# Re-ordering the end of the middle stage: picks of batch 6, a bank for the last logits, the place of scatters and of the first row loads

### Which function is being tuned?

```python
h = h + _L0_attn_ref(_layernorm(h, axis=-1), ...)
h = h + _L0_ffn_ref(_layernorm(h, axis=-1), ...)
# inside the second:
logits = xf @ w_g
topv, topi = jax.lax.top_k(logits, TOP_K)
...
mask = jax.nn.one_hot(jnp.swapaxes(topi, 0, 1), N_EXP, dtype=jnp.int32)
rank = jnp.cumsum(mask.reshape(TOP_K * N, N_EXP), axis=0).reshape(TOP_K, N, N_EXP) - 1
mask = mask * (rank < capacity)
...
exp_batches = jnp.einsum('nec,nd->ecd', sec_mask, xf)
h = jax.nn.gelu(jnp.einsum('ecd,edh->ech', exp_batches, c_fc), approximate=False)
exp_out = jnp.einsum('ech,ehd->ecd', h, c_proj)
out = jnp.einsum('nec,ecd->nd', cb, exp_out)
```

### Which lines change?

In VectorE's order, `picks` of batch 6 moves from the middle of step 7 to behind `stats3(7)` and `shift3(7)`, with `weights` and `slots` of batch 6 after it; `ranks` and `gate_exp` of batch 6 move to step 8 on TensorE and ScalarE. The logits and ranks of the last group use the bank `B_KV` instead of `B_R`, and wait for that bank's last reader instead of the slots of batch 6. GpSimd issues the second scatters of group 2 ahead of `rstd3(7)` instead of behind it. The sync engine issues the first two row loads of the expert stage at the end of the middle stage, once the scatters have landed and the last readers of the memory they fill are done.

```diff
+def expert_rows(s):
+    th = CTN // 2
+    return s["shared"][0:CT, 0:2 * th * ROW].rearrange("p (h t d) -> p h t d", h=2, t=th)
+
+def load_rows(sp, s, n):
+    xd = s["xd"][0:SLOTS, :].rearrange("(s t p) d -> s p t d", t=CTN // 2, p=CT)
+    sp.dma_start(expert_rows(s)[:, n % 2, :, :], xd[n]).then_inc(s["expert_phase"][f"xe_loaded{n % 2}"], 16)
...
+    LATE = len(GROUPS) - 1
+    def r_bank(i):
+        return B_KV if i == LATE else B_R
...   sync, middle stage
             sp.wait_ge(g["acc_filled"], START + 16 * (NT + 1))
+            sp.wait_ge(g["kv_mm"], START + NT)
+            sp.wait_ge(g["klog_mm"], START + NT)
+            sp.wait_ge(g["sw_first"], 16 * NT)
+            sp.wait_ge(g["sw_second"], 16 * NT)
+            for h in range(2):
+                load_rows(sp, s, h)
...   gpsimd
+                if b == B - 1:
+                    scatter(2, 1, range(tiles_before(2), tiles_before(3)))
                 rstd3(b)
-            scatter(2, 1, range(tiles_before(2), tiles_before(3)))
...   tensor, gate_logits
-                done = sum(1 for x in GROUPS if x[-1] < b)
-                pe.wait_ge(g["ranks_read"], START + done)
+                if b == GROUPS[LATE][0]:
+                    pe.wait_ge(g["keys_done"], START + NT)
+                else:
+                    done = sum(1 for x in GROUPS if x[-1] < b)
+                    pe.wait_ge(g["ranks_read"], START + done)
+                bank = r_bank(next(i for i, x in enumerate(GROUPS) if b in x))
...   tensor, end of a step
-                if prev and group_of(b - 1) is not None:
+                if b == B:
+                    ranks(LATE - 1)
+                    ranks(LATE)
+                elif prev and b < B - 1 and group_of(b - 1) is not None:
                     ranks(group_of(b - 1))
...   scalar
-                if prev and group_of(b - 1) is not None:
+                if b == B:
+                    gate_exp(LATE - 1)
+                    gate_exp(LATE)
+                elif prev and b < B - 1 and group_of(b - 1) is not None:
                     gate_exp(group_of(b - 1))
...   vector
-                if prev:
+                if prev and b < B:
                     shift3(b - 1)
...
-                if prev and group_of(b - 1) is not None:
+                if prev and b != B - 1 and group_of(b - 1) is not None:
                     picks(group_of(b - 1))
...
                     stats3(b)
+                if b == B - 1:
+                    shift3(b)
+                    picks(LATE - 1)
                 if prev and group_of(b - 1) is not None:
                     i = group_of(b - 1)
                     weights(i)
...   sync, expert stage
             for n in range(STEPS):
-                rows_in(n)
+                if n >= 2:
+                    rows_in(n)
```

More of the change, by code:

```diff
@@ L1252, in gate_logits @@
                     for c in range(DC):
-                        last = nc.tensor.matmul(ps[:, B_R, n * E:(n + 1) * E], XT[:, j, c, :], WG[:, c, :], start=(c == 0), stop=(c == DC - 1))
+                        last = nc.tensor.matmul(ps[:, bank, n * E:(n + 1) * E], XT[:, j, c, :], WG[:, c, :], start=(c == 0), stop=(c == DC - 1))
                 last.then_inc(g["logit_mm"], 1)
             def ranks(i):
-                nt = TPB * len(GROUPS[i])
+                nt, bank = TPB * len(GROUPS[i]), r_bank(i)
                 w = nt * TOPK * E
                 pe.wait_ge(g["picks_done"], START + i + 1)
-                nc.tensor.matmul(ps[:, B_R, R_RANK:R_RANK + w], striB[:], OHB[:, 0:nt, :, :].rearrange("p t k e -> p (t k e)"), start=True, stop=False)
-                nc.tensor.matmul(ps[:, B_R, R_RANK:R_RANK + w], onesB[:], CUMB[:, 0:nt, :, :].rearrange("p t k e -> p (t k e)"), start=False, stop=True)
-                nc.tensor.matmul(ps[:, B_R, R_TOT:R_TOT + E], onesB[:], CUMB[:, nt, 0, :], start=True, stop=True).then_inc(g["rank_mm"], 1)
+                nc.tensor.matmul(ps[:, bank, R_RANK:R_RANK + w], striB[:], OHB[:, 0:nt, :, :].rearrange("p t k e -> p (t k e)"), start=True, stop=False)
+                nc.tensor.matmul(ps[:, bank, R_RANK:R_RANK + w], onesB[:], CUMB[:, 0:nt, :, :].rearrange("p t k e -> p (t k e)"), start=False, stop=True)
+                nc.tensor.matmul(ps[:, bank, R_TOT:R_TOT + E], onesB[:], CUMB[:, nt, 0, :], start=True, stop=True).then_inc(g["rank_mm"], 1)
             for b in range(-1, B + 1):
@@ L1491, in picks @@
                 dve.wait_ge(g["logit_mm"], START + GROUPS[i][-1] + 1)
-                ch.link(nc.vector.tensor_copy(lg.rearrange("p t e -> p (t e)"), ps[:, B_R, t0 * E:(t0 + nt) * E]))
+                ch.link(nc.vector.tensor_copy(lg.rearrange("p t e -> p (t e)"), ps[:, r_bank(i), t0 * E:(t0 + nt) * E]))
                 for k in range(TOPK):
@@ L1524, in slots @@
                 w = nt * TOPK * E
-                inc = ps[:, B_R, R_RANK:R_RANK + w].rearrange("p (t k e) -> p t k e", k=TOPK, e=E)
+                inc = ps[:, r_bank(i), R_RANK:R_RANK + w].rearrange("p (t k e) -> p t k e", k=TOPK, e=E)
                 rk, at, ko = RK[:, 0:nt, :, :], AT[:, 0:nt, :, :], KO[:, 0:nt, :, :]
@@ L1529, in slots @@
                 dve.wait_ge(g["rank_mm"], START + i + 1)
-                ch.link(nc.vector.tensor_copy(TOT[:], ps[:, B_R, R_TOT:R_TOT + E]))
+                ch.link(nc.vector.tensor_copy(TOT[:], ps[:, r_bank(i), R_TOT:R_TOT + E]))
                 nc.vector.tensor_copy(rk[:, :, 0, :], inc[:, :, 0, :])
@@ L1647, in expert_phase @@
     PAIRS = ((0, 0), (0, 1), (1, 0))
-    xd = s["xd"][0:SLOTS, :].rearrange("(s t p) d -> s p t d", t=TH, p=CT)
     FCB = (2, 3, 4, 7)
@@ L1672, in rows_in @@
                     sp.wait_ge(g["meta_done"], START + n - 1)
-                sp.dma_start(XE[:, n % 2, :, :], xd[n]).then_inc(g[f"xe_loaded{n % 2}"], 16)
+                load_rows(sp, s, n)
             def weights_raw(x, which):
```

### What does the profiler show before the change?

How to read it: one execution, slowest core, us unless ns; L and a number is a source line. 1 busy time by engine, 2 the same in 40 slices (tenths; PEclk the granted TensorE clock), 3 DMA queues, 4 the chain that set the end, 5 groups by cost and what they waited for, 6 DMA issues and landing times. The chain is left out here.

```text
span 1485.2 us, 19305 instructions
## 1 busy us (share of the span) xinstructions
PE 1273.1 (86%) x7198; PEld 900.5 (61%) x7198; DVE 779.6 (52%) x1935; ACT 511.4 (34%) x1121; POOL 248.0 (17%) x248
## 2 busy tenths in 40 slices
PE   5885789999999999999749989895179999999991
PEld 3663455656565665656433545453069999999991
DVE  2786354747474656566372554545245545555530
ACT  1111234343333333343203434332043544534520
POOL 2000010101010111111120002221402323323332
PEclk9896779999999999999978999897579999999996
DMA  3163000003000300000014001110234344444324
GB/s 82 26 196 78 0 2 0 1 1 96 8 1 1 104 1 1 1 1 1 0 67 209 12 21 40 37 44 33 76 82 93 71 105 85 88 106 78 80 26 103
DMA packets 57724, 76.39 MB, mean 51 GB/s; under 512 B 11360, under 2 KB 51552, under 8 KB 57056
## 3 DMA queue, kind: packets, MB, share of 16 engines
q1 hardware_dynamic: 44080, 57.94, 13.1%
q0 software_dynamic: 11904, 15.31, 6.1%
q10 hardware_dynamic: 1648, 1.90, 0.4%
HBM read 49.62 MB, written 28.66 MB: 53 GB/s over the span
## 5 line engine op out<-in xcount | busy, mean ns | idle before, releaser
L1706 POOL DMA_INDIRECT mixed_rows<-shared,token_of x64 | 105.4, 1648 | 295.5 <-DMA mixed_rows<-shared,token_of 184.6
L869 DVE TENSOR_REDUCE neg_max<-banks 128x8 f32<-128x1024 f32 x64 | 78.2, 1222 | 132.1 <-PE banks L572 132.1
L1746 PE MATMUL banks<-w_proj_hi,gelu_hi 128*120 128x256 f32 x512 | 145.0, 283 | 2.0 <-DVE shared L1800 2.0
L1746 PE MATMUL banks<-w_proj_hi,gelu_lo 128*120 128x256 f32 x512 | 144.1, 281 | 0.0
L1746 PE MATMUL banks<-w_proj_lo,gelu_hi 128*120 128x256 f32 x512 | 143.6, 280 | 0.0
L1834 DVE TENSOR_TENSOR gelu_lo<-gelu_raw,gelu_hi 128x480 fp32r<-128x480 f32 x128 | 84.3, 659 | 88.5 <-ACT gelu_hi L1783 88.5
L1781 ACT ACTIVATE gelu_raw<-banks 128x480 f32<-128x480 f32 x128 | 71.4, 558 | 168.8 <-issue 160.8
L630 PE MATMUL banks<-h1T,w 128*128 128x512 f32 x256 | 126.8, 627 | 0.5 <-ACT h1T L776 0.5
L641 PE MATMUL banks<-w,ff1T 128*128 128x256 f32 x512 | 121.4, 385 | 0.8 <-ACT ff1T L782 0.8
L641 PEld LDWEIGHTS banks<-w,ff1T 128*128 128x128 f32 x512 | 94.6, 190 | 17.7 <-issue 4.6
L1731 PE MATMUL banks<-x_expertT_hi,w_fc_hi 128*128 128x480 f32 x256 | 98.6, 385 | 5.4 <-issue 5.4
(11 more groups left out here) (236 smaller groups left out, 2320.4 us busy)
## 6 DMA issues: line engine op xcount, KB each, us to landing
w<-in_L_txt_W SPq DMA_DIRECT2D x8, 1024.0 KB, 8.5
w_raw<-in_L_ffn_c_fc SPq DMA_DIRECT2D x8, 1024.0 KB, 7.0
w_raw<-in_L_ffn_c_proj SPq DMA_DIRECT2D x8, 1024.0 KB, 7.7
dispatched<-zero_rows SPq DMA_DIRECT2D x4, 1950.0 KB, 12.5
shared<-dispatched SPq DMA_DIRECT2D x16, 487.5 KB, 4.8
mixed_rows<-hidden SPq DMA_DIRECT2D x24, 128.0 KB, 1.8
tok_x<-in_x SPq DMA_DIRECT2D x8, 256.0 KB, 3.6
out<-mixed_rows SPq DMA_DIRECT2D x2, 768.0 KB, 7.6
```

The costliest lines, as they stand in the source:

```text
L869: ch.link(nc.vector.tensor_reduce(out=NM[:], in_=ps[:, BA:BA + 2, :].rearrange("p b (i l) -> p (b i) l", i=4), op=ALU.max, axis=AX.X, nega ...
L1706: pool.indirect_dma_start(out=s["acc"], out_offset=bass.IndirectOffsetOnAxis(ap=TI[:, n % RING, t:t + 1], axis=0), in_=YO[:, n % 2, t, :], ...
L1746: last = nc.tensor.matmul(ps[0:CT, 5 + t % 2, 0:D], GH[x][:, h, m, t * CT:(t + 1) * CT], PJ[e % 2][y][:, m, :], start=((m, x, y) == (0, 0, ...
```

### What were the times without the change?

| | |
|---|---|
| median of 3 runs | 1487.52 us (1484.97 to 1487.78) |
| profiled execution | 1487.18 us, span 1485.2 us |
| TensorE busy | 1273.1 us, 86% of the span |
| VectorE busy | 779.6 us, 52% |
| ScalarE busy | 511.4 us, 34% |
| GpSimd busy | 248.0 us, 17% |
| TensorE from 1060 to 1080 us | not busy, granted clock 0.50 |

### Faster or slower?

The edit saved 0.85% of the run time.

| | before | after |
|---|---|---|
| median | 1487.55 us (1484.97 to 1487.78) | 1474.39 us (1473.05 to 1475.95) |
| profiled execution, span | 1487.18 us, 1485.2 us | 1475.95 us, 1473.8 us |

The ratio is 0.9915, with a 95% interval of 0.9902 to 0.9928: 0.85% faster, 12.6 us by the ratio (10.7 to 14.6). The predicted time was 1477.0 us, range 1473.0 to 1482.0.

The account below looks back on a forecast made before the run. It took a serial chain of statistics, logits, picks, scatters, stage close and first row loads as the bound; 6.2 us plus 3.9 us gave 10.1 us, perhaps half a microsecond more: 1477.0 us, 8 times in 10 between 1473.0 and 1482.0.

Parts of the forecast that it names:

- Loads issued in place: Middle stage's close: of 6.1 us from last scatter's end to first row load, all but 2.2 us landing overlapped, saving 3.9 us.
- Picks and scatters: GpSimd's scatter queue at the middle stage's end: batch 7's six scatters end near 1063.4 instead of 1069.6, 6.2 us.
- The shift was expected 5.6 us earlier: VectorE: with batch 6's picks and slots off its path, batch 7's shift comes about 5.6 us earlier, near 1038.9.
- half a microsecond more: TensorE ahead of the last key sum: a shorter wait may give half a microsecond beyond the 10.1 us sum.
- The slower outcome: GpSimd: group 2's early scatters stretch, hold back the last rstd, early loads gain nothing: about 1492 us; slower, chance 0.03.

### Why was the prediction right, and which term was too small?

**Main cause.** The end of the middle stage is one serial chain, and the change shortened it in three places. From a mark that no part of the change shifts (VectorE's last key maximum of batch 7) to TensorE's first expert transpose, the kernel before took 52.11 us and the changed one 39.88 us. That is 12.23 us; the median fell by 13.2 us, from 1487.55 to 1474.39 (the interval of the ratio covers 10.7 to 14.6 us). The re-ordering of picks and scatters brought the last scatter 7.61 us forward, and the row loads issued in place brought 4.50 us more; the load itself gave 0.12. The rest, 404.7 us before and 404.6 us after, didn't change.

**Loads issued in place: 3.9 us predicted, 4.5 measured.** The prediction said that they would overlap the close of the stage, all but the landing of the last scatter. That was right, and with the loads alone put back into the expert stage the first transpose came 4.48 us later (1478.26 us in all, against 1485.96 us of the kernel before beside it). It was small by 0.6 us because the landing was taken as GpSimd's wait of 2.2 us between two groups of scatters. The sync engine's load starts 1.58 us after the last scatter's end (1063.02 to 1064.60 us), and 1.79 and 1.63 us after it in the two other kernels with early loads. For one DMA issued from GpSimd, the Trainium skill, page "DMA: Bandwidth & Descriptors", section "Anatomy of one DMA — SWDGE (gpsimd) path", gives a fixed cost of about 2.0 us, most of it the receipt of the write. The trace agrees in size: the profile has a median of 2.5 us from the issue of such a scatter to its landing, in which the moving of its data is counted too. From the start of the last scatter to the load it is 2.54 us.

**Picks and scatters: 6.2 us predicted, 7.6 measured.** The steps were right: picks of batch 6 (4.4 us) leave the path to batch 7's shift and fill VectorE's wait for logits; its slots (1.4 us of them were in the way) no longer stand before the shift; batch 6's scatters start right behind their slots; batch 7's slots are ready 3.06 us ahead of GpSimd. The shift was expected 5.6 us earlier and came 7.17 us earlier: 4.38 us by the picks, 1.43 by the slots, and 1.36 by a faster key sum on TensorE. This last term is the one mis-sized: the prediction gave "half a microsecond more" for a shorter wait of TensorE ahead of the last key sum, and did not name the clock. In the kernel before, TensorE waited 4.87 us ahead of the last key sum, the granted clock fell to 0.50 (the lower of its two levels, 1.2 GHz), and the sum's first four matmuls took 2.05 us. In the changed kernel the wait is 0.49 us, the clock stays at 1.00 (2.4 GHz) and they take 1.10 us. From VectorE's first product behind the key sums (`a_tmp`) to its last it is 2.14 us instead of 3.50: 1.36 us. With matmuls put into that wait of the kernel before, and nothing else changed, the same four took 1.03 us and the last scatter started 1.29 us sooner. So the clock is the cause of the shorter sum; the order of picks acts on it only through the wait that it removes. Whether this alone makes the kernel faster, its times don't show (ratio 0.9998, 0.9988 to 1.0007). The Trainium skill, page "TensorE: Matmul & The Clock Gate", section "What's actually happening", names 1.2 GHz for the idle state and 2.4 GHz for the busy one; the granted clocks of 0.50 and 1.00 agree.

**What each part is worth by itself was not in the prediction.** It worked out one time for both moves together. With the scatters alone put back, the first transpose came 2.23 us later; with picks, ranks and bank alone put back, 2.31 us later. Both together are worth 7.75 us (44.36 us with the loads put back, against 52.11). So the two overlap: beside the early loads, either move by itself still brings 5.4 to 5.5 us of the 7.75 (7.75 less 2.31 or 2.23). Without the scatter move, the six scatters (7.4 us) run while VectorE works on batch 6 anyway, and only the wait of 2.40 us for their landing is in the way; without the picks' move, GpSimd starts batch 6's scatters in time, and then stands 4.83 us for batch 7's slots.

**The slower outcome** that the prediction named, scatters that stretch and hold back the last rstd, did not come. The early ones took 0.96 us each, as before, the last ended at 1029.21 us, and GpSimd stood 8.20 us before the rstd.

**The bank is a condition, not a gain.** In the new order TensorE issues the ranks of batch 6 behind the logits of batch 7. In the old bank those logits wait until VectorE has read batch 6's ranks, so TensorE would wait for work that it issues itself later, and the kernel would never end. That follows from the order of the calls; no run tried it. In the old order the other bank had nothing to save: there VectorE had read the ranks of batch 6 by 1043.2 us, and the logits of batch 7 started at 1047.13 us, right behind their transposes.

**Left open.** The bank was put back only together with the picks. Neither the scatters nor the picks were tried alone on the kernel before; what is said of them rests on runs that put one back. The costs of 2.2 and 2.3 us are read from one trace each, as the times (ratios 0.9924 and 0.9929, each about 0.0016 either way) don't part them from the whole change.

### What carries over to other kernels?

Where two engines feed the end of a stage in turn, lay both queues on one time axis before adding gains: here each re-ordering was worth 2.2 to 2.3 us beside the other, and both together 7.75 us. A load that needs only data of the last stage can be issued by an idle queue at its end, as soon as the data has landed and the memory that it fills has been read for the last time, and hides the close of the stage (4.5 us here). When a change shortens a wait of TensorE, look at the granted clock behind the wait too: by the trace it was worth 1.36 us here, beside 4.4 us of work moved. When a move makes an engine wait for results of work that it issues itself later, as a shared bank would have done here, it needs a buffer of its own.

### What did the runs show of the hardware that was not expected?

The length of a matmul group behind a wait of 4.87 us doubled (2.05 us against 1.10 us for the same four), and 5.3 us of matmuls whose results nobody reads, put into the wait, brought it back to 1.03 us. In the changed kernel the granted clock was 0.50 from 1043.5 to 1069.2 us, in which TensorE ran 0.41 us of matmuls, and the first expert matmuls behind it took 0.60 us each; from 1079.1 us on, 9.9 us after the first expert transpose, they took about 0.38 us. In the kernel before it was the same from 1088.4 us on, 7.9 us after the first transpose; the end of the span doesn't show these 2 us (404.7 and 404.6 us).

The sync engine's load started 1.58 us after the end of the last scatter on GpSimd, while GpSimd's own next scatter, which waits for the same kind of landing, started 2.23 to 2.40 us after the end of the one before it. What makes up the difference isn't known.
